# Moving four pieces of set-up work in a two-pass attention and gate kernel: first loads, first biases, first state, a fill of ones

### What does this kernel compute?

```python
x = x + attn_a(layernorm(x))     # 16 heads, one shared key and value head, causal
x = x + ffn(layernorm(x))
x = x + attn_b(layernorm(x))     # 16 heads with their own keys and values, causal
x = x + ffn(layernorm(x))

def ffn(x):
    c = in_c
    for xt in x:                 # 32 steps, over the sequences
        f = sigmoid(xt @ wf.T + c @ uf.T + bf)
        i = sigmoid(xt @ wi.T + c @ ui.T + bi)
        g = tanh(xt @ wc.T + c @ uc.T + bc)
        c = f * c + i * g
    return tanh(x @ wo.T + (c @ uo.T + bo))
```

### What was edited?

Four pieces are moved. The 8 first tiles of the last stage are loaded ahead of the last store of `h_out` in pass B's last step, where they stood behind it and behind the load of `c_bias`. In steps -2 and -1 of pass B the adds of `c_bias` and of `x` (`b0 b1 r0 r1`) go from POOL to DVE. The first state of pass B is made in step -1 where it was made before step -2. The fill of rows 96 to 127 of `ks` with ones goes from the constants at the kernel's start to behind the first `lxr` (the scales of the first normalisation), with a semaphore of its own, for which PE waits at step 0.

```diff
-CONSTS = 3 + GROUPS
+CONSTS = 2 + GROUPS
...
+EARLY = (-2, -1)
...
# SP
+            x3_c, h_rows, out_c = rows(x3_dram), rows(hb_dram), rows(out)
+
+            def first_tiles():
+                wait(sp, pass_b, "scores_full", NB - 1, UA)
+                wait(sp, pass_b, "x_stored", XC, 0)
+                wait(sp, pass_b, "ho_stored", XC, 0)
+                for i in range(XC):
+                    sp.dma_start(x_c[i], x3_c[i]).then_inc(c_loaded[i], 16)
+                wait(sp, pass_b, "ln_x", NB - 1, LN_OPS)
+                wait(sp, pass_b, "x2_stored", NB - 1, 16)
+                wait(sp, pass_b, "high_e", NB - 1, 2)
+                wait(sp, pass_b, "v_moved", NB - 1, GROUPS)
+                for i in range(4, XC):
+                    sp.dma_start(h_c[i], h_rows[i]).then_inc(c_loaded[i], 16)
+                wait(sp, pass_b, "pv_done", NB - 1, GROUPS * NQ)
+                for i in range(4):
+                    sp.dma_start(h_c[i], h_rows[i]).then_inc(c_loaded[i], 16)
+
             def step(ph, b0, b, w):
                 for u in range(UA):
                     for use in items_of(ph.name, "SP", u):
+                        if use == "hst" and b0 == NB and not ph.shared:
+                            first_tiles()
                         if happens(use, b0):
                             item(ph, b0, b, w, use)
...
             load_bo()
-            (the same waits and loads)
...
# POOL
-            pool.memset(ks[ROWS:P, :, :], 1.0).then_inc(consts, 1)
-            pool.wait_ge(consts, 1)
...
-                        if happens(use, b0):
+                        if happens(use, b0) and not (b0 in EARLY and use in ("b0", "b1", "r0", "r1")):
                             item(ph, b, w, use)
+                if ph.shared and b0 == -2:
+                    wait(pool, ph, "ln_x", b + OFF["lxr"], 2 * TB + 2)
+                    pool.memset(ks[ROWS:P, :, :], 1.0).then_inc(key_ones, 1)
+                    pool.wait_ge(key_ones, 1)
...
# DVE, in step(), behind the items of position u
+                    if not ph.shared and b0 in EARLY and u == UA // 2 - 6:
+                        if b0 == EARLY[-1]:
+                            first_state(1)
+                        for i in range(2):
+                            add_bias(ph, b + OFF["b0"], i)
+                        for i in range(2):
+                            add_output(ph, b + OFF["r0"], i)
...
+            def add_bias(ph, n, i):
+                half = h_in[:, 2 * i:2 * i + 2, :]
+                wait(dve, ph, "hb_loaded", n, 16)
+                dve.tensor_tensor(half, half, c_bias[:, 2 * i:2 * i + 2, :], ALU.add).then_inc(S["hb_sum"], 1)
+
+            def add_output(ph, n, i):
+                half = x_in[:, 2 * i:2 * i + 2, :]
+                wait(dve, ph, "x_loaded", n, 16)
+                wait(dve, ph, "h_tanh", n, i + 1)
+                dve.tensor_tensor(half, half, h_in[:, 2 * i:2 * i + 2, :], ALU.add).then_inc(S["x2_sum"], 1)
...
-                if ph.shared:
-                    first_state(1)
...
# PE
+                if ph.shared and b0 == 0:
+                    pe.wait_ge(key_ones, 1)
```

More of the change, by code:

```diff
@@ L322, in build @@
         work_free = [sem(f"work_free{i}") for i in range(2)]
-        zeroed, consts = sem("zeroed"), sem("consts")
+        zeroed, consts, key_ones = sem("zeroed"), sem("consts"), sem("key_ones")
         w_raw = [sem(f"w_raw{i}") for i in range(6)]
@@ L474, in _ @@
             load_bo()
[L476 to L490, removed]
             wait(sp, pass_b, "x_stored", NB - 1, 16)
```

### What did one profiled run look like?

The page is one execution under the profiler, slowest core; times in us unless marked ns, Lnnn a source line. Parts: engine busy times, 40 slices in busy tenths (PEclk is TensorE's granted clock), DMA queues, the critical chain, the costliest instruction groups (busy, mean ns, idle before and its releaser), DMA issues.

```text
span 4364.9 us, 113707 instructions
## 1 busy us (share of the span) xinstructions
PE 4149.0 (95%) x29596; PEld 2716.5 (62%) x29596; DVE 3464.1 (79%) x11788; ACT 2529.5 (58%) x5027; POOL 1785.4 (41%) x3727
## 2 busy tenths in 40 slices
PE   6999999999999999999899999999999999999970
PEld 3666666666666666666566666666666666666650
DVE  6888888888888888874778878888888888888737
ACT  3566656655666666653466666666666666666532
POOL 3343333333343333332344444444444444444318
PEclk8999999999999999999999999999999999999985
DMA  3222233222332222221444444444444444444329
GB/s 102 76 81 76 77 87 86 78 75 77 86 85 74 79 83 86 81 69 54 134 117 122 123 117 122 124 116 122 124 116 122 125 115 122 126 115 122 104 105 377
DMA packets 357855, 467.14 MB, mean 107 GB/s; under 512 B 54272, under 2 KB 306688, under 8 KB 357760
## 3 DMA queue, kind: packets, MB, share of 16 engines
q1 hardware_dynamic: 357760, 466.02, 37.0%
HBM read 286.00 MB, written 177.73 MB: 106 GB/s over the span
## 4 chain that ended last, share of the span: by engine, by line
PE 87%; issue 5%; ACT 3%; POOL 2%; DVE 2%; DMA 1%; SPq 0%; ACTq 0%; POOLq 0%; DVEq 0%
PE ps_w L978 40%; PE ps_y L1071 14%; PE ps_max L1044 13%; PE ps_exp L1056 12%; PE ps_w L994 6%; ACT probs L690 1%; POOL ks L623 1%; POOL qs L623 1%; PE ps_w L1096 1%; DVE ps_max L828 1%; DVE rest L846 1%; ACT parts L651 0%; ACT y_raw L695 0%; ACT xT_h L640 0%; PE ps_w L1029 0%
## 5 line engine op out<-in xcount | busy, mean ns | idle before, releaser
L828 DVE CUSTOM_DVE_ANT_0 ps_max<-ps_max,neg_mask 128x512 f32<-128x512 f32 (+3 forms) x4096 | 1930.2, 513 | 511.1 <-PE ps_max L1044 505.9
L549 POOL TENSOR_SCALAR_AFFINE_SELECT probs<-probs 128x128 f32<-128x128 f32 (+2 forms) x2816 | 1002.3, 363 | 2189.8 <-ACT probs L690 2166.2
L690 ACT ACTIVATE probs<-ps_exp 128x512 f32<-128x512 f32 (+1 forms) x2816 | 1457.4, 558 | 412.9 <-PE ps_exp L1056 301.5
L1044 PE MATMUL ps_max<-ks,qs 96*128 96x512 bf16 (+3 forms) x4096 | 970.0, 304 | 29.7 <-DVE row_max L828 24.9
L1056 PE MATMUL ps_exp<-qs,ks 98*128 98x512 bf16 (+3 forms) x4096 | 943.5, 303 | 8.4 <-ACT probs L690 4.5
L1071 PE MATMUL ps_y<-probs,v_sb 128*32 128x512 f32 (+3 forms) x8192 | 700.4, 442 | 10.1 <-POOL probs L549 9.0
L1044 PEld LDWEIGHTS ps_max<-ks,qs 96*128 96x128 bf16 x4096 | 347.6, 98 | 426.4 <-DVE row_max L828 197.4
L1056 PEld LDWEIGHTS ps_exp<-qs,ks 98*128 98x128 bf16 x4096 | 349.8, 98 | 382.6 <-ACT probs L690 141.3
L828 DVE DVE_READ_ACCUMULATOR2_ANT row_max<- 128x1 f32 x4096 | 582.0, 142 | 0.0
L702 ACT ACTIVATE gate<-ps_w,col 128x512 f32<-128x512 f32 x384 | 263.2, 685 | 546.0 <-PE ps_w L978 546.0
L1071 PEld LDWEIGHTS ps_y<-probs,v_sb 128*32 128x32 f32 x8192 | 194.9, 109 | 293.5 <-issue 173.5
(11 more groups left out here) (113 smaller groups left out, 6661.8 us busy)
## 6 DMA issues: line engine op xcount, KB each, us to landing
scratch<-parts SPq DMA_DIRECT2D x576, 128.0 KB
qs<-scratch SPq DMA_DIRECT2D x256, 192.0 KB, 3.0
qs<-scratch SPq DMA_DIRECT2D x256, 128.0 KB, 3.1
x_dram<-x_new SPq DMA_DIRECT2D x64, 512.0 KB, 3.8
ks<-scratch SPq DMA_DIRECT2D x128, 192.0 KB, 3.5
x_in<-x SPq DMA_DIRECT2D x32, 512.0 KB, 3.8
qs<-scratch SPq DMA_DIRECT2D x256, 64.0 KB, 3.0
x_res<-x SPq DMA_DIRECT2D x32, 512.0 KB, 3.8
```

The costliest lines, as they stand in the source:

```text
L549: pool.affine_select(out=pr, in_=pr, compare_op=ALU.is_ge, fill=0.0, base=0, pattern=[[0, k], [1, P]], channel_multiplier=-1).then_inc(S[" ...
L690: act.activation(probs[:, P_AT[u], 0:used], ps_exp[:, E_AT[u], 0:used], ACT.Exp)\
L828: ins = dve.tensor_tensor_reduce(out=bank, in0=bank, in1=neg_mask[:, T - width:T], scale=1.0, scalar=LOWEST, op0=ALU.add, op1=ALU.max, acc ...
L1044: ins = pe.matmul(bank, qs[0:ROWS, 4 * g + j, qb * P:(qb + 1) * P], ks[0:ROWS, 4 * g if ph.shared else 4 * g + j, 0:width], start=True, st ...
```

### What were the times without the change?

| What | Value |
|---|---|
| Median of 3 runs (lowest to highest) | 4362.98 us (4362.14 to 4364.95) |
| The profiled execution's own time; its span | 4366.65 us; 4364.9 us |
| Busy share: PE, DVE, ACT, POOL | 95%, 79%, 58%, 41% |
| Chain that ended last, by engine | PE 87%, issue 5%, ACT 3%, POOL 2%, DVE 2%, DMA 1% |
| DMA in the last of 40 slices | 377 GB/s, busy 9 tenths |
| Loads of `x_in` from `x`, 512 KB each, issue to landing | 3.8 us (median) |
| First `x_in` load of the kernel is issued | 1.27 us |
| End of pass A: last gate (line 702) starts; `c_bias` adds (line 956) start, last | 2050.74; 2060.42, 1.29 us |
| First row maximum of pass B (line 828) in the chain | 2096.00 us |

### Did it help?

About level: a run takes 0.17% less time than it did.

The changed kernel takes 4357.29 us (median of 20 runs, 4356.35 to 4361.69), the kernel before 4364.16 us (20 runs, 4361.39 to 4368.99): ratio 0.9983, 95% interval 0.9977 to 0.9989. By the medians that is faster by 6.9 us; the ratio puts it at 0.17%. The profiled execution took 4360.00 us, with a span of 4358.2 us where it was 4364.9 us.

The account below looks back on a forecast made before the run. The prediction took three places, each bounded by another thing: constants and input, TensorE's warm-up and VectorE's work, then the last stage's bias. 4363 - 4.7 + 2 - 14.5 = 4345.8, so 4346 us, 8 in 10 between 4339 and 4352.

Parts of the forecast that it names:

- The start: At the kernel's start: constants end near 3.6 us, first sums begin at about 5.5 instead of 10.55; 4.7 us gained.
- The change of pass, first half: Pass A to B: normalised tile about 4 us earlier, but 12.74 us of TensorE warm-up matmuls leave nearly no gain.
- The change of pass, second half: Next step: first state (about 4 us) and two pairs of adds precede the first row maxima; 2 us lost.
- The end: Last stage: loads there by about 4220, bias at 4232, GpSimd begins at 4234.6 instead of about 4249; 14.5 us gained.
- The path named for a slower end: Last stage: transfers raise cadence from 3.4 to 3.9 us (16 us back), pass change loses 6: about 4366; chance 0.02.
- The sum: Whole kernel: 4363 - 4.7 + 2 - 14.5 = 4345.8 us.

### Why was the prediction wrong?

The prediction said 4346 us, a gain of 17, and 4339 to 4352 in 8 of 10 cases; measured were 4357.29 us, a gain of 6.9. That is within 0.2% of the kernel before, to which it gave a chance of 0.04. The main cause of the measured gain is that the last stage's first tiles are loaded early, ahead of the last store and the bias: with that alone the kernel before took 4350.35 us instead of 4363.36. The main cause of the miss is the fill: its move away from the kernel's start was forecast to gain 4.7 us there, and the start became 2.6 us longer.

- **The start.** Without GpSimd's fill of ones the constants were to end near 3.6 us and the first sums to begin at about 5.5; that held (3.59 and 5.46; the input's 3.8 us to landing fit when counted from the end of its issue, at 1.68). The step that failed is what the moved fill costs, "it may slow the VectorE operations beside it a little", at most 0.3 us in the sum: the fill was put exactly beside the first normalisation, since both wait for the same scales. One of the four operations of 0.40 us took 7.09, until 0.15 us after the fill's end. TensorE, idle for 8.5 us meanwhile, then ran eight transposes in 1.97 us (1.04 before) and eleven warm-up matmuls in 2.35 (1.36 before), at the lower of its two clock levels (1.2 against 2.4 GHz): the granted clock was 0.50 of full speed from 17.4 to 21 us, and 0.85 as a mean over the first 35 us, where it was 1.00 before. Together the first row maximum came 2.6 us later than before, not 4.7 earlier. With the same fill moved to where VectorE had no normalisation, it came 5.2 us earlier than before, and the kernel took 4348.63 us. The Trainium skill, on the page "SBUF — State Buffer", section "Who interferes with whom", says that a `tensor_scalar` which takes both SBUF port pairs of VectorE and a GpSimd instruction exclude each other, and that whichever comes second is blocked for the whole of the other's instruction, not slowed. By that rule the operation ends with the fill, and the trace agrees (16.41 against 16.26), though not on the order: by its start times the operation was 0.02 us ahead of the fill (9.32 and 9.34).
- **The change of pass, first half.** With the adds of the biases on VectorE and the first state made later, the normalised tile was to come about 4 us earlier, but the 100 warm-up matmuls of TensorE, 12.74 us long, were said to leave almost no gain at the first transposes of pass B. The tile did come 3.7 us closer to pass A's last gate (19.59 us behind it instead of 23.32), and the warm-up still ended last, but it took 11.08 us, so that the transposes came 1.5 us closer (22.20 us instead of 23.69). The clock makes the difference: in the kernel before it was granted at 0.50 of full speed from 2064 to 2066 us, early in the warm-up, and 0.93 as a mean from 2050 to 2075; in the change it stayed at 1.00. Why it fell isn't shown: with the adds on VectorE the warm-up took 11.08 in all four executions, with the adds on GpSimd 12.74 and 12.37, and TensorE had been idle for about 3 us ahead of it in each. By itself the shorter warm-up would have been worth some 0.4 us, an estimate: the kernel before had its tile at 2074.06 and its transposes at 2074.43. The earlier tile had to come with it.
- **The change of pass, second half.** That the first state and the adds, now ahead of VectorE's first row maxima, would delay them was right as a mechanism, but the term was too small: 2 us estimated, 3.8 measured (24.64 us from the transposes to the first row maximum, 20.81 before), and 1.0 more up to the second group of row maxima, as TensorE, 3.66 us idle, came back with matmuls of 0.61 us instead of 0.39 (granted clock 0.50 from 2100 to 2106 us). VectorE has 7.4 us of work and waits there (2092.32 to 2099.68), and only some 4 us were free (4.03 idle before). With the first state alone put back to where it was, most of the first loss and all of the second went (21.46 and 8.98 us), and the kernel took 4353.39 us.
- **The end.** The step was that the last stage's first tiles, loaded early, are there before the bias, and that the bias then sets GpSimd's first add. It held: the transfers ended at about 4227, 23 us behind the issue of the first, and VectorE's first add waited for the bias alone. The size, 14.5 us forecast and 13.85 measured (15.02 us from the last gate to GpSimd's first add, 28.87 before), is close in part by luck. The prediction set the first add of the kernel before at about 4249, where its row shows 4250.02. And it took the 11 us from the last gate to the bias from pass A; in pass B they were 12.3, and 12.3 in the kernel before at this place too. There the 24 matmuls of the bias started every 0.235 us, in pass A every 0.117; why isn't shown, as the granted clock reads 1.00 in both. From the first add to the end the stage took 115.9 us instead of 114.9. Executions with the same early loads took from 112.1 to 115.9, so no loss is shown by that. The path named for a slower end, tiles that come no faster than the transfers allow, shows only in small: the first adds start every 3.29 us as before, and VectorE first waits for a tile 18 us behind GpSimd's first add (4260.40), before 37 us behind it (4286.80), but from the first add to the last the mean cadence is 3.55 us, where it was 3.52.
- **The sum.** By the two profiled executions: +2.6 at the start, -0.5 in the middle of pass A, -1.5 and +3.8 at the change of pass, +1.7 in the rest of pass B, -13.85 and +1.0 in the last stage, which is -6.7, the difference of the spans. The forecast was -17.2; 7.3 of the 10.5 us between them are the start's. No run has both the fill and the first state in a better place, so what the change could be worth at best isn't measured.

### What carries over to other kernels?

Before an instruction of GpSimd is moved "behind" another, look at what VectorE does in the moments after it: here 6.92 us of fill beside 1.4 us of normalisation put the first row maximum at 37.74 us, the same fill in plain sight ahead of all work at 35.14, and the same fill thirteen microseconds later at 29.92. An engine that is idle at a place has only so much free time there: count the work moved in, with its waits, against the idle time in the row ahead of the next critical instruction (here 4.03 us). Loads that depend on nothing late belong ahead of the store and the bias that do; that alone was 13 us here, for a change in the order of issue.

### What was not expected of the hardware?

A single VectorE operation of 0.40 us stretched to 7.09 us beside one GpSimd fill, while sums (1.40 us) and an operation that reads PSUM (0.69 us) beside the same fill kept their lengths.

Adds of GpSimd lengthen VectorE's operations too. In the kernel before, they ran beside the first state of pass B:

```profile
2062.50 2.67 POOL L599 TENSOR_TENSOR h_in<-h_in,c_bias 128x512 f32<-128x512 f32 x2 [34.49 <-DMA h_in<-ha_dram]
2063.00 2.46 DVE L786 TENSOR_SCALAR cell<-cell,col 128x512 f32<-128x512 f32 x2
2065.13 3.12 POOL L605 TENSOR_TENSOR x_in<-x_in,h_in 128x512 f32<-128x512 f32 x2
2065.49 1.65 DVE L789 CAST c_h<-cell 128x1024 fp32r<-128x1024 f32 x1
2067.17 2.17 DVE L791 TENSOR_TENSOR c_l<-cell,c_h 128x1024 fp32r<-128x1024 f32 x1
```

With the first state at the same place and the adds on VectorE behind it, the three took 0.88, 0.69 and 1.23 us:

```profile
2062.75 0.88 DVE L796 TENSOR_SCALAR cell<-cell,col 128x512 f32<-128x512 f32 x2
2063.66 0.69 DVE L799 CAST c_h<-cell 128x1024 fp32r<-128x1024 f32 x1
2064.39 1.23 DVE L801 TENSOR_TENSOR c_l<-cell,c_h 128x1024 fp32r<-128x1024 f32 x1
```

So the first state cost VectorE 7.3 us before, memset included, and 3.8 without GpSimd beside it. In the last stage the same pair of engines seems to take turns: VectorE's add of 128x1024, 1.23 us alone, reads 3.36 us there, and GpSimd's add 3.32, which no longer fits either engine's work alone. From the timeline of the kernel after:

```profile
4249.89 3.36 DVE L992 TENSOR_TENSOR xn<-xn,c_bias 128x1024 f32<-128x1024 f32 x1
...
4255.41 3.32 POOL L633 TENSOR_TENSOR qs<-qs,x_in 128x1024 f32<-128x1024 f32 x1
4258.70 3.32 POOL L633 TENSOR_TENSOR qs<-qs,xn 128x1024 f32<-128x1024 f32 x1
...
4290.64 2.33 POOL L633 TENSOR_TENSOR qs<-qs,v_next 128x1024 f32<-128x1024 f32 x1
```

At the last of these lines VectorE was idle, from 4288.47 to 4292.48; there GpSimd's add reads 2.33. The 3.29 us from one add to the next are 2.29 of GpSimd and the 1.0 that the chain of the kernel before shows as "issue" between its adds; the prediction said only that this cadence should stay, not what sets it. That the two take turns is read from these lengths; no run here tests it for the last stage.
